# Alternating the two kinds of scan states in a Mamba-style vision kernel, with one PSUM pair for each kind

**Profile.** How to read it: one execution, slowest core, us unless ns; L and a number is a source line. 1 busy time by engine, 2 the same in 40 slices (tenths; PEclk the granted TensorE clock), 3 DMA queues, 4 the chain that set the end, 5 groups by cost and what they waited for, 6 DMA issues and landing times.

```text
span 33642.0 us, 438571 instructions
## 1 busy us (share of the span) xinstructions
PE 25268.5 (75%) x160128; PEld 20680.9 (61%) x160128; DVE 23997.4 (71%) x15664; ACT 17080.7 (51%) x25670; POOL 19990.2 (59%) x8397
## 2 busy tenths in 40 slices
PE   7777777777777777777777777777777777777777
PEld 6666566656665666666666666666656665666656
DVE  7777677767776777677767777777767776777777
ACT  5555454545544545455544555555445554545555
POOL 6655555555555555555556666655555555555666
PEclk8888888888888888888888888888888888888888
DMA  2111111111111111111111111111111111111222
GB/s 70 61 64 63 61 63 58 64 61 63 64 60 64 61 60 64 60 64 61 59 67 57 62 61 64 64 64 64 57 67 61 60 64 60 64 60 61 66 73 72
DMA packets 684090, 2111.39 MB, mean 63 GB/s; under 512 B 64545, under 2 KB 222746, under 8 KB 672454
## 3 DMA queue, kind: packets, MB, share of 16 engines
q1 hardware_dynamic: 681718, 2080.62, 18.2%
HBM read 1943.00 MB, written 140.51 MB: 62 GB/s over the span
## 4 chain that ended last, share of the span: by engine, by line
issue 37%; POOL 33%; PE 17%; DVE 7%; ACT 5%; DMA 1%; POOLq 0%; DVEq 0%; SPq 0%; ACTq 0%
POOL h L511 15%; POOL db L499 14%; POOL delta L480 3%; PE ps L966 3%; PE ps L1046 2%; PE ps L1052 2%; DVE ps L817 2%; PE ps L935 2%; DVE delta L802 2%; PE ps L895 1%; PE ps L915 1%; PE ps L1033 1%; PE ps L980 1%; DVE h L812 1%; PE ps L942 1%
## 5 line engine op out<-in xcount | busy, mean ns | idle before, releaser
L511 POOL TENSOR_TENSOR h<-h,bc 128x1024 f32<-128x1024 f32 (+1 forms) x4640 | 11154.1, 2409 | 7430.3 <-DVE h L812 7428.1
L966 PE MATMUL ps<-bc,duT 128*128 128x128 f32 (+1 forms) x74240 | 10752.3, 306 | 4251.1 <-DVE h L812 2521.0
L966 PEld LDWEIGHTS ps<-bc,duT 128*128 128x128 f32 (+1 forms) x74240 | 10020.2, 215 | 4882.1 <-DVE h L812 2881.9
L812 DVE TENSOR_TENSOR_SCAN h<-h,ps 128x1024 f32<-128x1024 f32 (+1 forms) x4640 | 10566.0, 2281 | 3324.8 <-PE ps L966 3078.7
L817 DVE TENSOR_TENSOR_SCAN ps<-ps,db 128x1024 f32<-128x1024 f32 (+1 forms) x2784 | 6355.9, 2283 | 2094.9 <-ACT ps L680 1353.9
L499 POOL TENSOR_TENSOR db<-du,bc 128x1024 f32<-128x1024 f32 (+1 forms) x2784 | 6579.8, 2363 | 6.6 <-POOL du L485 6.6
L680 ACT ACTIVATE h<-delta,A 128x1024 f32<-128x1024 f32 (+1 forms) x4640 | 5225.5, 1139 | 847.4 <-PE ps L980 829.7
L680 ACT ACTIVATE ps<-delta,A 128x1024 f32<-128x1024 f32 (+1 forms) x2784 | 3101.2, 1114 | 3758.8 <-DVE h L812 1958.2
L980 PE MATMUL ps<-ident,h 128*128 128x128 f32 (+1 forms) x37120 | 4811.5, 278 | 181.8 <-ACT yT L664 89.5
L980 PEld LDWEIGHTS ps<-ident,h 128*128 128x128 f32 (+1 forms) x37120 | 4280.5, 145 | 1065.5 <-issue 774.5
L664 ACT ACTIVATE yT<-ps 128x1024 f32<-128x1024 f32 (+1 forms) x920 | 929.4, 1010 | 6579.4 <-PE ps L980 5741.3
(11 more groups left out here) (91 smaller groups left out, 17176.9 us busy)
## 6 DMA issues: line engine op xcount, KB each, us to landing
bc<-rows_parked SPq DMA_DIRECT2D x3168, 512.0 KB, 4.8
bc<-rows_parked SPq DMA_DIRECT2D x352, 384.0 KB, 4.6
z_parked<-bc SPq DMA_DIRECT2D x36, 1536.0 KB, 5.1
bc<-z_parked SPq DMA_DIRECT2D x36, 1536.0 KB, 8.1
x_between<-bc SPq DMA_DIRECT2D x72, 768.0 KB, 5.7
bc<-x_between SPq DMA_DIRECT2D x40, 768.0 KB, 4.8
x_next<-x_between SPq DMA_DIRECT2D x36, 768.0 KB, 4.7
rows_parked<-bcr SPq DMA_DIRECT2D x160, 128.0 KB, 5.1
```

What stands on the lines that cost most here:

```text
L511: e.tensor_tensor(out=h_, in0=h_, in1=bc[0:P, 1, n, :], op=ALU.mult).then_inc(mulc_done.sem, 1)
L812: e.tensor_tensor_scan(backward(h_, k), backward(h_, k), backward(pair, k), 0.0, ALU.mult, ALU.add).then_inc(scan_done.sem, 1)
L966: ins = e.matmul(ps[0:P, 2 * (s % 2) + c // 4, 128 * (c % 4):128 * (c % 4) + 128], duT[:, tile, 128 * c:128 * c + P], bc[:, 0, n, 128 * c: ...
```

**Timings so far.**

- median of 3 runs: 33619.21 us (33618.5 to 33634.33)
- profiled execution, its own time: 33643.75 us
- its span: 33642.0 us
- PE, matmuls: 25268.5 us, 75%
- DVE (VectorE): 23997.4 us, 71%
- POOL (GpSimd): 19990.2 us, 59%
- ACT (ScalarE): 17080.7 us, 51%
- mean granted TensorE clock: 0.879 of full speed

**Computes.**

```
delta = softplus(einsum(dts, dt_w) + dt_b)         # per direction k: [d, l]
A = -exp(A_logs)
h_t = exp(delta_t * A_n) * h_(t-1) + (delta_t * u_t) * B_(n,t)   # per state n
y_t = sum over n of h_t * C_(n,t)
ys = y + Ds * xs ; the four directions are added
y = layer_norm(y) * z ; x = x + y @ out_w
x = x + gelu(layer_norm(x) @ w1 + b1) @ w2 + b2    # 9 layers; then scan and layer norm once more
```

**Change tried.** The eight states of a group become DODODODO, four of each kind where there were five D and three O, so that D states have the even PSUM pair and O states the odd one. ScalarE makes the diagonals of B in three portions, one a step, and a diagonal of the next block is made during the last tile of this one and just after it. In the softplus, 1+e and its logarithm stay in the PSUM pair of the side work (`ST`) and no longer go through `duT` and `du`; the stages are numbered anew, with VectorE's two operations apart, and the pair is given back later (after the sum, no longer after the Relu). GpSimd makes its product for an O state three steps ahead, after the product with C, where it was two ahead and before it. The plan of the side work is laid out anew.

```diff
-KIND = "DODDODDO"
+KIND = "DODODODO"
...
-        def chain(b, *later):
-            return (b, 0), (b + 1, 1), (b + 2, 2, 3, 4), (b + 3, 5), (b + 9, 6)
...
-        LAST = ((("delta", 2), chain(30)),
-                (("next rows",), ((41, 0), (42, 1), (43, 2), (44, 3), (45, 4))), (("next bt",), ((46, 0), (47, 1))))
-        PLAN_3 = planned((("delta", 0), chain(8)), (("delta", 1), chain(19)), *LAST)
-        FIRST_3 = planned((("delta", 1), ((24, 0, 1), (25, 2, 3, 4), (26, 5), (31, 6))), *LAST)
-        TURN_3 = planned((("turn", 0), ((13, 0), (14, 1))), (("turn", 1), ((23, 0), (24, 1))),
-                         (("turn", 2), ((34, 0), (35, 1))))
+        def chain(b, turned):
+            return (b, 0), (b + 1, 1, 2, 3), (b + 2, 5, 6), (b + 3, 4), (turned, 7)
+
+        NEXT = ((("next rows",), ((42, 0), (43, 1), (44, 2), (45, 3), (46, 4))), (("next bt",), ((47, 0, 1),)))
+        PLAN_3 = planned((("delta", 0), chain(8, 17)), (("delta", 1), chain(19, 28)), (("delta", 2), chain(30, 39)), *NEXT)
+        FIRST_3 = planned((("delta", 1), ((24, 0, 1, 2, 3, 5), (25, 4, 6), (31, 7))),
+                          (("delta", 2), chain(32, 40)), *NEXT)
+        TURN_3 = planned((("turn", 0), ((14, 0), (15, 1))), (("turn", 1), ((25, 0), (26, 1))),
+                         (("turn", 2), ((36, 0), (37, 1))))
...
-            delta=lambda k, tile, stage: unit(("delta", k, tile), relu_done, k * T + tile + 1)
-            if stage == 0 else unit(("duT", k, tile), duT_done, k * T + tile + 1) if stage == 6 else None,
+            delta=lambda k, tile, stage: unit(("delta", k, tile), sum_done, k * T + tile + 1)
+            if stage == 0 else unit(("duT", k, tile), duT_done, k * T + tile + 1) if stage == 7 else None,
...  GpSimd
                 def step(s):
-                    times_b(s + 2)
                     if KIND[s % NB] != "D":
                         return
...
                     e.tensor_tensor(out=h_, in0=h_, in1=bc[0:P, 1, n, :], op=ALU.mult).then_inc(mulc_done.sem, 1)
+                    times_b(s + 3)
...  ScalarE
                     if stage == 2:
                         e.wait_ge(e_done.sem, I.at(e_done, i + 1))
+                        e.activation(bank2(ST, P), sp_e[0:P, :], ACT.Identity, bias=one[0:P, 0:1])\
+                            .then_inc(s_done.sem, 1)
+                    if stage == 4:
+                        e.wait_ge(rem_done.sem, I.at(rem_done, i + 1))
+                        e.activation(bank2(ST, P), bank2(ST, P), ACT.Ln).then_inc(ln_done.sem, 1)
...
-                        e.activation(duT[0:P, tile, :], sp_e[0:P, :], ACT.Identity, bias=one[0:P, 0:1])\
-                            .then_inc(s_done.sem, 1)
...
-                        e.activation(du[0:P, tile, :], duT[0:P, tile, :], ACT.Ln).then_inc(ln_done.sem, 1)
...
-                    if s < ND - 2:
-                        diagonal(0, D_N[s + 2])
-                    if s >= 2:
-                        before = place(T, s - 2)
-                        blk = before[0] // T + 1
-                        if before[3] == T - 1 and KIND[before[4]] == "D" and blk < K * NH:
-                            diagonal(blk, before[4])
+                    if s < ND - 1:
+                        diagonal(0, s + 1, 0, 1)
+                    blk, q = divmod(s - T * NB + NB - 1, T * NB)
+                    if 0 <= blk < K * NH - 1 and q < 3 * ND:
+                        diagonal(blk + 1, q // 3, q % 3, 3)
...  VectorE
-                    if stage == 4:
-
+                    if stage == 3:
                         e.wait_ge(s_done.sem, I.at(s_done, i + 1))
-                        e.scalar_tensor_tensor(out=sp_e[0:P, :], in0=duT[0:P, tile, :], scalar=-1.0,
+                        e.scalar_tensor_tensor(out=sp_e[0:P, :], in0=bank2(ST, P), scalar=-1.0,
                                                in1=sp_e[0:P, :], op0=ALU.add, op1=ALU.subtract)\
                             .then_inc(rem_done.sem, 1)
+                    if stage == 5:
                         e.wait_ge(ln_done.sem, I.at(ln_done, i + 1))
-                        e.scalar_tensor_tensor(out=d, in0=du[0:P, tile, :], scalar=ln_one[0:P, 0:1],
+                        e.scalar_tensor_tensor(out=d, in0=bank2(ST, P), scalar=ln_one[0:P, 0:1],
                                                in1=d, op0=ALU.subtract, op1=ALU.add).then_inc(sum_done.sem, 1)
```

More of the change, by code:

```diff
@@ L181, in build @@
         dts_done = count("dts_done", 0, K, K)
-        relu_done = count("relu_done", 0, K * 3, K * CT)
         bt_done = count("bt_done", 0, K, K)
@@ L239, in planned @@
             return plan
-        def chain(b, *later):
-            return (b, 0), (b + 1, 1), (b + 2, 2, 3, 4), (b + 3, 5), (b + 9, 6)
-        LAST = ((("delta", 2), chain(30)),
-                (("next rows",), ((41, 0), (42, 1), (43, 2), (44, 3), (45, 4))), (("next bt",), ((46, 0), (47, 1))))
-        PLAN_3 = planned((("delta", 0), chain(8)), (("delta", 1), chain(19)), *LAST)
-        FIRST_3 = planned((("delta", 1), ((24, 0, 1), (25, 2, 3, 4), (26, 5), (31, 6))), *LAST)
-        TURN_3 = planned((("turn", 0), ((13, 0), (14, 1))), (("turn", 1), ((23, 0), (24, 1))),
-                         (("turn", 2), ((34, 0), (35, 1))))
+        def chain(b, turned):
[6 more added lines that the diff above has]
+                         (("turn", 2), ((36, 0), (37, 1))))
         PLAN_2 = planned((("rows",), ((1, 0), (2, 1), (3, 3), (4, 4))), (("bt",), ((5, 0), (6, 1))),
-                         (("delta", 0), ((8, 0, 1), (9, 2, 3, 4), (10, 5), (15, 6))),
-                         (("delta", 1), ((16, 0, 1), (17, 2, 3, 4), (18, 5), (23, 6))))
+                         (("delta", 0), ((8, 0, 1, 2, 3), (9, 4, 5, 6), (15, 7))),
+                         (("delta", 1), ((16, 0, 1, 2, 3), (17, 4, 5, 6), (23, 7))))
         TURN_2 = planned((("turn", 0), ((13, 0, 1),)), (("turn", 1), ((21, 0, 1),)))
@@ L279, in at_start @@
                 bt(0, stage)
-            for stage in range(7):
+            for stage in range(8):
                 delta_of(0, 0, stage)
@@ L476, in delta_of @@
                     i, d = k * T + tile, delta[0:P, tile, :]
-                    if stage == 5:
+                    if stage == 6:
                         e.wait_ge(rem_done.sem, I.at(rem_done, i + 1))
@@ L511, in step @@
                     e.tensor_tensor(out=h_, in0=h_, in1=bc[0:P, 1, n, :], op=ALU.mult).then_inc(mulc_done.sem, 1)
+                    times_b(s + 3)
                 at_start(T, idle, idle, delta_of)
-                times_b(0)
                 times_b(1)
@@ L616, in delta_of @@
                         e.activation(sp_e[0:P, :], bank2(ST, P), ACT.Abs, bias=bias).then_inc(abs_done.sem, 1)
-                        e.activation(delta[0:P, tile, :], bank2(ST, P), ACT.Relu, bias=bias)\
-                            .then_inc(relu_done.sem, 1)
+                        e.activation(delta[0:P, tile, :], bank2(ST, P), ACT.Relu, bias=bias)
                     if stage == 1:
@@ L623, in delta_of @@
                         e.wait_ge(e_done.sem, I.at(e_done, i + 1))
+                        e.activation(bank2(ST, P), sp_e[0:P, :], ACT.Identity, bias=one[0:P, 0:1])\
[3 more added lines that the diff above has]
+                        e.activation(bank2(ST, P), bank2(ST, P), ACT.Ln).then_inc(ln_done.sem, 1)
+                    if stage == 7:
+                        e.wait_ge(st_full.sem, I.at(st_full, I.unit[("duT", k, tile)] + 1))
                         if k >= 1:
                             e.wait_ge(dbt_done.sem, I.at(dbt_done, upto("D", last)))
-                        e.activation(duT[0:P, tile, :], sp_e[0:P, :], ACT.Identity, bias=one[0:P, 0:1])\
-                            .then_inc(s_done.sem, 1)
[L628 to L631, removed]
-                        e.activation(du[0:P, tile, :], duT[0:P, tile, :], ACT.Ln).then_inc(ln_done.sem, 1)
-                    if stage == 6:
-                        e.wait_ge(st_full.sem, I.at(st_full, I.unit[("duT", k, tile)] + 1))
                         e.activation(duT[:, tile, :].rearrange("p (c d) -> p c d", c=TOK)[:, :, 0:P],
@@ L645, in turn, with diagonal @@
                             .then_inc(turn_done.sem, 1)
-                def diagonal(blk, n):
+                def diagonal(blk, j, part, parts):
                     k, nh = divmod(blk, NH)
[L650 to L653, removed]
+                    n = D_N[j]
+                    if part == 0:
+                        if blk:
+                            e.wait_ge(dbt_done.sem, I.at(dbt_done, upto("D", (blk * T - 1) * NB + n + 1)))
+                        e.wait_ge(bt_done.sem, I.at(bt_done, k + 1))
+                    for c in range(part, TOK, parts):
                         ins = e.activation(bc[:, 0, n, 128 * c:128 * c + 128], ident[:, :], ACT.Identity,
                                            scale=BT[:, k % 2, c, nh * NB + n:nh * NB + n + 1])
-                    ins.then_inc(diag_made.sem, 1)
+                    if part == parts - 1:
```

(6 more changed lines are left out.)

**Forecast.** VectorE's pace in the scans was taken as the bound: 578 us of work plus stalls of 18 and 25 give 621 instead of 708 us; 36 x 87 + 4 x 58 = 3,360 us less, so 30,260 us, range 29,500 to 31,400.

**Effect.** Change in run time: -7.4%.

The kernel after takes 31,140.81 us (31,119.06 to 31,157.32) against 33,626.04 us before, measured beside it: ratio 0.926, 95% interval 0.9244 to 0.9277, so 2,485 us less. The forecast was 30,260 us, by a sum of 3,360 us less.

What follows compares the result with a forecast made beforehand.

Steps and rivals of the forecast that it cites:

- That VectorE sets the pace and isn't kept busy: In an image's scans VectorE sets the pace, working 561.95 of 708.0 us, idle 74.3 before D scans and 56.3 before O.
- That the order DODDODDO is the cause: In the scans, where D follows D, TensorE has one 2.28 us scan to fill a pair; alternating gives 2283 + 1225 ns.
- VectorE's own work: In an image's scans, +29 us for more O states and -15 us for softplus sums bring VectorE to about 578 us.
- The 24 more products with C: In each image's scans, 24 more O states cost VectorE 24 x 1.225 = +29 us.
- The softplus sum: VectorE's sums, 2613 ns from SBUF, should take about 1.25 us from PSUM, -15 us an image.
- GpSimd's side products: In the scans, two products of 2.4 us a tile push GpSimd past its slack, about 1.5 us x 12 = 18 us.
- Other waits: Stalls that stay in an image's scans: stretches at the lower TensorE clock, diagonals and ends, about 25 us.
- The closing images: The 4 closing images save two thirds of the 87 us of the other 36: 4 x 58 us.
- The way to the other side: ScalarE's and GpSimd's one-step margins fail, VectorE keeps 146 us idle, 37 x 14 us added: about 34,150 us; slower 0.05.

**Why the prediction was right in direction and range, and too high in its gain.**

**The main cause.** In the scans VectorE was idle 146 us of 708 in an image, for the most part waiting for other engines, and the change takes more than half of that away: 65.6 us of 631 are left. Over the whole run VectorE idles 2,737 us less while it works 239 us more. Two parts of the change remove the same waits, above all those for TensorE's next product. Alternating the kinds alone brought 33,634 down to 32,081 us; the new plan of the side work (with GpSimd's new order) alone brought it to 32,529 us; both together gave 32,500 us, so they don't add. VectorE's idle before its scans shows why: 5,420 us before, 2,459 with the alternation alone, 3,808 with the plan alone, 2,314 with both. So beside the alternation the plan finds only 145 us of it left, and it adds 586 us of waiting before VectorE's softplus operations and 187 before its product with C. On top of these, making the diagonals in portions brought the time to 31,886 us and the softplus intermediates in PSUM to 31,141 us. Put together in that order: 1,553 - 419 + 614 + 745 = 2,493 us, against 2,485 measured beside another run of the kernel before.

**That VectorE sets the pace and isn't kept busy: right.** Before D scans its idle in an image fell from 74.3 to 14.7 us, before O scans from 56.3 to 17.8.

**That the order DODDODDO is the cause: half right, and the step that failed.** The places of the waits for TensorE were right: 62.7 of the 81 us that D scans waited for it lay on the two D states that come directly behind another D scan, and with the kinds alternating and nothing else changed, 1,553 us went. But the order was named as the one cause. With the alternation undone and all else kept the kernel took 31,382 us, only 241 us more. The longest waits, 6.4 to 7.0 us three times an image, began with TensorE standing 4.1 to 5.8 us at a side job, the turn of B's rows, that waited for a copy by ScalarE. With the alternation alone, TensorE still stood there 3.1 to 4.9 us and the scans behind came 1.0 to 2.2 us late; so these waits need both the short cover and the blocked queue, and either part of the change cures most of them. A wait of that size in the timeline should have been followed back to its start before all of it was put down to the kinds. The page "TensorE: Matmul & The Clock Gate" of the Trainium skill, in the section "Part 3: Packing small matmuls — row/col tiling", states that matmuls start and end strictly in program order; this trace agrees, as the sum and the product came out behind the blocked turn.

The order was also blamed for the wait of O scans for ScalarE, 36.9 us in an image. Of these, 31.2 us lay on state 4, whose exponential ScalarE makes behind its copy of y, mostly directly; the O states 1 and 7, covered by one D scan as well, had 5.6 us (once, at the image's start) and none. With the kinds put back and all else new, 35.6 us of this wait were there again. So what the alternation removes here is an O state behind that copy; a D state there still waited 9.5 us.

**VectorE's own work: close, in part by luck.** Forecast 578 us in an image, measured 565 (the forecast's own terms, 562 + 29 - 15, give 576). The 24 more products with C cost 1.225 us each, as forecast. The softplus sum (the second of VectorE's two softplus operations) went from 2613 to 1263 ns, where 1.25 us was forecast for reading it from PSUM. But with the softplus put back in SBUF and all else kept, the sum still took only 1310 ns, and the other softplus operation 2288. So the new schedule had already taken the sum out of GpSimd's way, and PSUM mattered for the other operation, which the forecast left out (1,560 ns before, 1218 after).

**GpSimd's side products: right.** The two softplus products that GpSimd makes for each tile were forecast to cost 18 us of stall in an image. Measured were 17.8 us before O scans, in ten pieces of 1.3 to 2.2 us.

**Other waits: undersized.** Forecast 25 us, measured 47.8 (65.6 - 17.8). Left out were 22.2 us before the product with C, of which 11.9 us are TensorE's sum coming late for one of two buffers and about 10 us the 0.1 us from a scan to the operation that reads it, 96 times; and 8.9 us before the softplus operations, where VectorE waits for ScalarE. So the scans took 631 us and not 621. Images lie 67.2 us closer (810.3 against 877.5), not 87. The difference of 19.8 us is these 10; 3.5 because the window of 708 us reached 6.0 us past the last product and that of 631 us 2.5; 4.4 because this image's scans shortened by 73.5 us and those of all images by 69.1 in the mean; and 1.9 in which the stages outside the scans grew. 36 x 19.8 = 713 us of the miss.

**The closing images: mis-sized.** They were given two thirds of an image's saving, 58 us, by their number of steps, with no window of their own. They went from 512.3 to 492.7 us, 19.6 us each: 154 us of the miss. The alternation even costs them: with it undone they took 481.8 us. 713 + 154 = 867 us of the 881 us between forecast and measurement.

**The way to the other side** was that ScalarE and GpSimd, given only one step's time for the next exponential and product, would be late and leave VectorE's idle time as it was. They held: no O scan in the image waited for its exponential. It is worth noting how near the parts come to cancelling: beside the new plan, with the diagonals whole and the softplus in SBUF, the alternation was worth 30 us, no more than runs of one kernel differ.

**What to carry to other kernels.**

When a consumer waits for a producer, count what covers the producer (here one scan of 2.28 us, or a scan and a product, 3.5 us) and also what stands ahead of it in its own queue; a fix of either may take most of the gain, and two fixes of one wait are not to be added. Undo each part of a large change by itself as well as doing it by itself: the alternation was worth 1,553 us alone and 241 us last. When an operation got as fast as forecast, look whether it did so for the reason forecast. Stages with another number of tiles get a row of their own in the sum.

**What the runs showed of the hardware.**

An operation of VectorE with both input tensors in SBUF was stretched when it started during a GpSimd product on SBUF data. In the timeline of the kernel before (VectorE's two softplus operations and GpSimd's product with C):

```profile
5076.83 1.20 DVE L798 SCALAR_TENSOR_TENSOR sp_e<-duT,sp_e 128x1024 f32<-128x1024 f32 x1
...
5076.99 3.25 POOL L511 TENSOR_TENSOR h<-h,bc 128x1024 f32<-128x1024 f32 x1 [1.03 <-DVE h L812]
5077.95 3.39 DVE L802 SCALAR_TENSOR_TENSOR delta<-du,ln_one,delta 128x1024 f32<-128x1024 f32 x1
```

The second operation starts while GpSimd works and takes 3.39 us; the first started just before GpSimd and kept its 1.20 us. GpSimd's own takes 3.25 where 2.36 us is usual beside VectorE's other work. Over that run, the 252 sums that started during a GpSimd product took 3.37 to 3.40 us and the 212 that met none 1.27 to 1.28. With one of the two inputs in PSUM all 464 of them took 1255 to 1285 ns, and all 464 of the other operation 1194 to 1226, though 389 of these started during a GpSimd product. Put back into SBUF, that other one averaged 2288 ns and the run got 745 us longer. The page "SBUF — State Buffer" of the Trainium skill, under "Who interferes with whom", states that a VectorE instruction with two SBUF inputs contends with a GpSimd instruction that reads SBUF, and one with at most one SBUF input, outside the 2-port modes, doesn't; the traces agree, and the scans and the product with C, each with an operand in PSUM, kept 2277 to 2284 ns and 1225 ns in every run.

The mean granted clock of TensorE was 0.879 before, 0.912 with the old kinds and all else new, and 0.872 after: the fastest kernel has the lowest of the three. Ahead of each product its TensorE also stands idle longest, 1.28 us in the mean against 0.92 before and 0.73 with the old kinds. That this is what lowers the clock isn't shown; with the alternation alone the idle was 1.48 us at 0.863, and with alternation and plan together 1.42 us at 0.849. At the lower clock (0.50 granted) a product took 3.78 us instead of 2.05, and whether that cost 1.68 us or 0.36 us went with what VectorE had to do meanwhile: one D scan, or a whole O state ahead of it.
